# A delta-rule recurrence with a mixture of experts: U of the last two blocks in PSUM, the last tiles on two engines, other places for the chain's sums

**Profiler page.** The page is one execution under the profiler, slowest core; times in us unless marked ns, Lnnn a source line. Parts: engine busy times, 40 slices in busy tenths (PEclk is TensorE's granted clock), DMA queues, the critical chain, the costliest instruction groups (busy, mean ns, idle before and its releaser), DMA issues.

```text
span 2805.4 us, 35474 instructions
## 1 busy us (share of the span) xinstructions
PE 1991.2 (71%) x11430; PEld 1330.0 (47%) x11430; DVE 2612.6 (93%) x4243; ACT 1068.2 (38%) x2730; POOL 1113.9 (40%) x1132
## 2 busy tenths in 40 slices
PE   2979999999950338889997999789981545215442
PEld 1434665456620325646764677547750435204441
DVE  7289899999999996899999999999999999999994
ACT  4545334544110004445444544454442323222332
POOL 5141012201008761241114111321118898897776
PEclk9989999999975669999998999999995777557776
DMA  7459522322214773223322332223214544333432
GB/s 183 133 182 281 161 79 72 98 85 76 91 51 122 207 212 100 72 79 115 111 71 81 106 127 73 79 91 134 80 48 104 134 105 94 90 75 72 96 79 75
DMA packets 287202, 303.47 MB, mean 108 GB/s; under 512 B 31860, under 2 KB 264088, under 8 KB 282792
## 3 DMA queue, kind: packets, MB, share of 16 engines
q1 hardware_dynamic: 262440, 267.56, 31.2%
q0 software_dynamic: 24576, 33.64, 5.8%
HBM read 170.87 MB, written 130.24 MB: 107 GB/s over the span
## 4 chain that ended last, share of the span: by engine, by line
DVE 64%; PE 16%; issue 8%; DMA 7%; POOL 3%; ACT 1%; SPq 1%; POOLq 0%; ACTq 0%; DVEq 0%
DVE work L1472 9%; DVE d_ps L1463 9%; DVE work L1458 8%; DVE prod_q L1492 8%; PE t_ps L583 5%; PE h_ps L583 4%; DMA xs_scratch<-row_flat,posi 3%; PE q_ps L644 3%; DVE d_ps L1482 3%; DVE work L1467 2%; DMA row_flat<-xh_scratch 2%; DVE wu L1427 2%; DVE work L1423 2%; DVE work L1398 1%; DVE work L1335 1%
## 5 line engine op out<-in xcount | busy, mean ns | idle before, releaser
L644 PE MATMUL q_ps<-prod_q,ident 128*128 128x128 f32 x4096 | 570.0, 306 | 412.7 <-DVE prod_q L1492 323.5
L644 PEld LDWEIGHTS q_ps<-prod_q,ident 128*128 128x128 f32 x4096 | 551.8, 220 | 442.4 <-DVE prod_q L1492 338.8
L1122 POOL TENSOR_SCALAR svar<-ssq 128x1 f32<-128x1 f32 x156 | 83.2, 534 | 816.2 <-ACT xhl L904 814.5
L1472 DVE TENSOR_TENSOR work<-work 128x512 f32<-128x512 f32 x512 | 368.5, 720 | 0.6
L1463 DVE TENSOR_REDUCE d_ps<-work 128x32 f32<-128x512 f32 x512 | 351.5, 687 | 0.3
L1458 DVE TENSOR_TENSOR work<-d_ps,wu 128x512 f32<-128x512 f32 x512 | 351.5, 687 | 0.3
L1492 DVE TENSOR_TENSOR prod_q<-d_ps,qg 128x1024 f32<-128x1024 f32 x256 | 311.8, 1218 | 38.4 <-PE q_ps L644 38.4
L1477 DVE TENSOR_REDUCE delta<-work 128x128 f32<-128x512 f32 x512 | 346.3, 676 | 0.3
L730 PE MATMUL y_ps<-wp,passing 128*128 128x256 f32 x1248 | 309.2, 391 | 0.6 <-ACT passing L921 0.6
L1136 POOL DMA_INDIRECT row_flat<-ys_scratch,posi x128 | 245.7, 1919 | 52.7 <-DMA row_flat<-ys_scratch,posi 20.9
L583 PE MATMUL h_ps<-xT,wp 128*128 128x512 f16 x1152 | 263.3, 387 | 0.0
(11 more groups left out here) (228 smaller groups left out, 3424.8 us busy)
## 6 DMA issues: line engine op xcount, KB each, us to landing
qkv_scratch<-passing SPq DMA_DIRECT2D x96, 256.0 KB, 2.5
kqv<-qkv_scratch SPq DMA_DIRECT2D x24, 1024.0 KB, 8.7
xs_scratch<-zeros SPq DMA_DIRECT2D x39, 514.0 KB, 4.2
xT<-xs_scratch SPq DMA_DIRECT2D x39, 514.0 KB, 5.2
wp<-w_scratch SPq DMA_DIRECT2D x39, 512.0 KB
wp<-in_w SPq DMA_DIRECT2D x39, 512.0 KB
ys_scratch<-row_flat SPq DMA_DIRECT2D x78, 256.0 KB, 2.3
row_flat<-xh_scratch SPq DMA_DIRECT2D x128, 128.0 KB, 2.9
```

The source lines that it names most:

```text
L644: last = nc.tensor.matmul(q_ps[:, 0:QG * DH * CH].rearrange("p (k x) -> p k x", k=QG), ident[:, :], src[:, :, i, :], start=i == 0, stop=i ...
L1472: at_o[h] = step(V.tensor_tensor(po[h], kg[:, n, :, :].rearrange("p (o i) c -> p o i c", o=1).broadcast_to(JIC), bc_mid(uj[:, n, h * HJ:(h ...
```

**Old kernel.**

| what | value |
|---|---|
| median of 3 runs | 2813.03 us (2807.34 to 2813.52) |
| profiled execution, time and span | 2807.18 us, 2805.4 us |
| busy: VectorE, TensorE, GpSimd, ScalarE | 93%, 71%, 40%, 38% |
| chain that ended last, by engine | DVE 64%, PE 16%, issue 8%, DMA 7%, POOL 3% |
| L1472, mean of one, 1520 to 1760 us | 683 ns |
| L1472, mean of one, 2440 to 2740 us | 778 ns |

**Computes.**

```python
# per token: LayerNorm, then two branches, joined as out = x + s * silu(g)
xn = layernorm(x)                       # x: (8, 1024, 256)
# branch s: 16 heads of 16, a recurrence over 1024 tokens
def step(S, inp):
    qt, kt, vt, at, bt = inp
    v_hat = jnp.einsum('bij,bi->bj', S, kt)
    err = vt - v_hat
    S = at[:, None, None] * S + bt[:, None, None] * (kt[:, :, None] * err[:, None, :])
    o = jnp.einsum('bij,bi->bj', S, qt)
    return (S, o)
...
s = (O * lax.rsqrt(jnp.mean(O * O, -1) + EPS) * rms_w * gate) @ Wo
# branch g: 8 experts, top 2 per token, hidden 512, LayerNorm, exact GELU
h = gelu(layernorm(xn @ w1 + b1)); y = h @ w2 + b2
g = layernorm(sum_of_top2(y * weight) + xn)
```

**Change tried.** In blocks 6 and 7 (`BESIDE`) U is written to `u_now` in PSUM, used from there by `ku_prod`, and copied to `uj` for `finish`. Of the last 8 tiles GpSimd finishes four and VectorE the other four, and each gates one half. The groups of sums get other places: ten instead of seven among the row tiles, 42 instead of 40 done before the experts, one after the first hidden product, and earlier places behind that.

```diff
-Q_SCATTER = 40
-Q_ROWS = {29: 33, 34: 34, 39: 35, 44: 36, 49: 37, 54: 38, 59: 39}
-Q_HALVES = {1: 41, 2: 42, 3: 44, 4: 45, 5: 46, 6: 48, 17: 49, ..., 28: 64, 39: 65, ..., 74: 96}
-Q_TILES = {7: 97, 9: 98, ..., 27: 112, 38: 113, ..., 57: 127, 58: 128}
-G_STORE5, G_HEADS7, G_STORE6 = 1, 6, 30
+Q_SCATTER = 42
+Q_FIRST = 43
+Q_ROWS = {25: 33, 29: 34, 33: 35, 38: 36, 42: 37, 46: 38, 50: 39, 54: 40, 58: 41, 62: 42}
+Q_HALVES = {0: 44, 1: 45, 2: 46, 3: 48, 13: 49, ..., 25: 64, 36: 65, ..., 70: 96}
+Q_TILES = {4: 97, 5: 98, ..., 25: 112, 36: 113, ..., 56: 127, 57: 128}
+G_STORE5, G_HEADS7, G_STORE6 = 1, 3, 27
+SHARED = NG - HB
+BESIDE = 6
...
+        u_now = d_ps[:, DH * DH + DH * CH:DH * DH + 2 * DH * CH].rearrange("p (j c) -> p j c", j=DH)
...
             hidden(0)
+            queries(Q_FIRST)
...
-            for half in range(2):
-                gated(NB - 1, half)
-            for n in range(KEPT, NG):
+            gated(NB - 1, 0)
+            for n in range(KEPT, SHARED):
                 product(n)
...
+            def u_place(tau, n, h):
+                return (u_now if tau >= BESIDE else uj[:, n, :, :])[:, h * HJ:(h + 1) * HJ, :]
+
+            def keep_u(tau, n):
+                if tau >= BESIDE:
+                    chain_done(max(at_u))
+                    V.tensor_copy(uj[:, n, :, :], u_now).then_inc(s["u_kept"], 1)
+                    at_k[0] += 1
...
+            def second_half(tau, n, part):
                 if part == 0:
-                    ku_prod(n, 1)
+                    ku_prod(tau, n, 1)
+                    keep_u(tau, n)
...
+            V.tensor_tensor(og[:, 1, :, HT:], og[:, 1, :, HT:],
+                            oT_v[:, :, HB:, :].rearrange("p g b t -> p g (b t)"), ALU.mult).then_inc(s["og_last"], 1)
+            for n in range(SHARED, NG):
...
+                V.tensor_tensor(z_of(n), z_of(n), s_sb[:, n % RING, :], ALU.mult).then_inc(s["last_mul"], 1)
...
+                V.tensor_tensor(z_of(n), z_of(n), residual_of(n), ALU.add).then_inc(s["last_done"], 1)
```

More of the change, by code:

```diff
@@ L50 @@
      144: 30, 146: 32}
-Q_SCATTER = 40
-Q_ROWS = {29: 33, 34: 34, 39: 35, 44: 36, 49: 37, 54: 38, 59: 39}
[L53 to L61, removed]
-G_STORE5, G_HEADS7, G_STORE6 = 1, 6, 30
+Q_SCATTER = 42
+Q_FIRST = 43
+Q_ROWS = {25: 33, 29: 34, 33: 35, 38: 36, 42: 37, 46: 38, 50: 39, 54: 40, 58: 41, 62: 42}
+Q_HALVES = {0: 44, 1: 45, 2: 46, 3: 48, 13: 49, 14: 50, 15: 51, 16: 52, 17: 53, 18: 55, 19: 56, 20: 57, 21: 58, 22: 59, 23: 61, 24:
+     62, 25: 64, 36: 65, 37: 66, 38: 67, 39: 69, 40: 70, 41: 71, 42: 72, 43: 74, 44: 75, 45: 76, 46: 77, 47: 78, 48: 80, 59:
+     82, 60: 83, 61: 84, 62: 85, 63: 86, 64: 88, 65: 89, 66: 90, 67: 91, 68: 92, 69: 94, 70: 96}
+Q_LAST = {1: 97, 2: 98, 4: 99, 5: 100, 6: 101, 8: 102, 9: 103, 10: 104, 12: 105, 13: 106, 15: 107, 16: 108, 17: 109, 19: 110, 20:
+     111, 22: 112, 33: 113, 34: 114, 36: 115, 37: 116, 39: 117, 40: 118, 41: 119, 43: 120, 44: 121, 46: 122, 47: 123, 48:
+     124, 50: 125, 51: 126, 53: 127, 54: 128}
+Q_TILES = {4: 97, 5: 98, 7: 99, 8: 100, 9: 101, 11: 102, 12: 103, 13: 104, 15: 105, 16: 106, 18: 107, 19: 108, 20: 109, 22: 110,
+     23: 111, 25: 112, 36: 113, 37: 114, 39: 115, 40: 116, 42: 117, 43: 118, 44: 119, 46: 120, 47: 121, 49: 122, 50: 123, 51:
+     124, 53: 125, 54: 126, 56: 127, 57: 128}
+G_STORE5, G_HEADS7, G_STORE6 = 1, 3, 27
 KEPT = NG - B
+SHARED = NG - HB
+BESIDE = 6
 LN_EPS = 1e-5
@@ L255, in bass_delta_moe @@
         u_full u_free gd_ready stage_out0 stage_out1 stage_out2 stage_out3
-        heads_in heads_free prepared chain pq_full q_full q_free o_ready o_out
+        heads_in heads_free prepared chain u_kept pq_full q_full q_free o_ready o_out
         gmax gexp dgate sel_ready pre_full ddisp pos_ready et_ready
@@ L260, in bass_delta_moe @@
         fx_in0 fx_in1 fx_in2 fx_in3 fx_in4 fx_in5 fx_in6 fx_in7 ga0 ga1 ga2 ga3 ga4 ga5 ga6 ga7 fsum fneg fctr fsum2 fvar frstd z_norm fmul z_ready z_silu
-        og_in0 og_in1 oT_in og_done s_full s_free ax_in0 ax_in1 ax_in2 ax_in3 a_mul res_done out0 out1 out2 out3""".split()
+        og_in0 og_in1 oT_in og_done s_full s_free ax_in0 ax_in1 ax_in2 ax_in3 a_mul res_done og_last last_mul last_done out0 out1 out2 out3""".split()
         s = {n: sem(n) for n in names}
@@ L527, in out_store @@
             def out_store(g):
-                sp.wait_ge(s["res_done"], g + 1)
+                if g < SHARED:
+                    sp.wait_ge(s["res_done"], g + 1)
+                else:
+                    sp.wait_ge(s["last_done"], g - SHARED + 1)
                 sp.dma_start(tile_of(out, g), z_of(g)).then_inc(out_s[g % RING], 16)
@@ L571, in _ @@
             oT_load(NB - 1)
-            for g in range(KEPT, NG):
-                out_store(g)
+            for b in range(HB):
+                out_store(SHARED + b)
+                out_store(KEPT + b)
             for sl in range(RING):
@@ L752, in _ @@
                 tau, b = n // B, n % B
-                if b % HB == 0:
+                if n == SHARED:
+                    pe.wait_ge(s["og_last"], 1)
+                elif b % HB == 0:
                     pe.wait_ge(s["og_done"], tau * 2 + b // HB + 1)
@@ L942, in _ @@
             squares(0)
+            takes(Q_FIRST)
             for u in range(2 * TILES):
@@ L1463, in w_sum, with u_of, ku_prod @@
                 at_v[h] = step(V.tensor_reduce(vh[h], pw[h], AX, ALU.add))
-            def u_of(n, h):
+            at_k = [0]
+            def u_place(tau, n, h):
[5 more added lines that the diff above has]
+                    at_k[0] += 1
+            def u_of(tau, n, h):
                 chain_done(at_v[h])
-                at_u[h] = step(V.tensor_tensor(uj[:, n, h * HJ:(h + 1) * HJ, :],
+                dve.wait_ge(s["u_kept"], at_k[0])
+                at_u[h] = step(V.tensor_tensor(u_place(tau, n, h),
                                                wu[:, n, :, DH + h * HJ:DH + (h + 1) * HJ].rearrange("p c j -> p j c"), vh[h], ALU.subtract))
-            def ku_prod(n, h):
+            def ku_prod(tau, n, h):
                 chain_done(at_u[h])
                 at_o[h] = step(V.tensor_tensor(po[h], kg[:, n, :, :].rearrange("p (o i) c -> p o i c", o=1).broadcast_to(JIC),
-                                               bc_mid(uj[:, n, h * HJ:(h + 1) * HJ, :], DH), ALU.mult))
+                                               bc_mid(u_place(tau, n, h), DH), ALU.mult))
             def ku_sum(n, h):
@@ L1495, in q_prod @@
                 at_q[0] = c + 1
-            def second_half(n, part):
+            def second_half(tau, n, part):
                 if part == 0:
-                    ku_prod(n, 1)
+                    ku_prod(tau, n, 1)
+                    keep_u(tau, n)
                 elif part == 1:
@@ L1508, in chunk @@
                 if n > 0:
-                    second_half(n - 1, 0)
+                    second_half(tau, n - 1, 0)
                 w_sum(n, 0)
                 if n > 0:
-                    second_half(n - 1, 1)
-                u_of(n, 0)
+                    second_half(tau, n - 1, 1)
+                u_of(tau, n, 0)
                 if n > 0:
-                    second_half(n - 1, 2)
-                ku_prod(n, 0)
+                    second_half(tau, n - 1, 2)
+                ku_prod(tau, n, 0)
                 q_prod(tau, n)
@@ L1521, in chunk @@
                 next_state(n, 0)
-                u_of(n, 1)
+                u_of(tau, n, 1)
             def finish(tau):
                 for part in range(3):
-                    second_half(NCH - 1, part)
+                    second_half(tau, NCH - 1, part)
                 chain_done(cn[0])
+                if tau >= BESIDE:
+                    dve.wait_ge(s["u_kept"], at_k[0])
                 acc = wu_flat[:, 0:DH * TB].rearrange("p (n j c) -> p n j c", n=NCH, j=DH)
@@ L1573, in _ @@
                     dispatch()
+            dve.wait_ge(s["og_in1"], 16 * (NB // 2))
+            dve.wait_ge(s["oT_in"], 32 * NB)
+            V.tensor_tensor(og[:, 1, :, HT:], og[:, 1, :, HT:],
+                            oT_v[:, :, HB:, :].rearrange("p g b t -> p g (b t)"), ALU.mult).then_inc(s["og_last"], 1)
+            for n in range(SHARED, NG):
+                dve.wait_ge(s["z_silu"], n + 1)
+                dve.wait_ge(s["s_free"], n + 1)
+                V.tensor_tensor(z_of(n), z_of(n), s_sb[:, n % RING, :], ALU.mult).then_inc(s["last_mul"], 1)
+                dve.wait_ge(s["last_mul"], n - SHARED + 1)
+                dve.wait_ge(fx_in_s[n % FRING], 16 * (NG // FRING + 1))
+                V.tensor_tensor(z_of(n), z_of(n), residual_of(n), ALU.add).then_inc(s["last_done"], 1)
 def kernel(**inputs):
```

**Estimate beforehand.** VectorE's recurrence, busy 93% of the span, and the chain of waits behind it set the end. Gains of 20 + 8 + 3.5 + 4, about 35 us, less 2 for the last gather tiles, gave 2780 us, range 2758 to 2802.

**After the run.** New time over old: 0.9823, so faster.

| | before | after |
|---|---|---|
| median of 4 runs | 2813.05 us | 2762.73 us (2757.45 to 2765.38) |
| ratio, 95% interval | | 0.9823 (0.9804 to 0.9843), 50 us less |
| profiled execution, span | 2805.4 us | 2763.6 us |

The two profiled executions lie 41.8 us apart, less than the medians: the one of before is the fastest of its four runs and the one of after the slowest.

A forecast was written before the change was run, and what follows sets the result against it.

The forecast's parts named there:

- second term: Product with U beside GpSimd, blocks 6 and 7: 17.6 us of collisions won, 14 us of copies paid, net 3.5 us.
- The waits at the experts' beginning: VectorE's waits for sums (23.0 us) and copies (10.6 us): earlier groups remove about 20 and some 8 us.
- What the output tiles take back: Last tiles of the gather stage, in front of the last store, may partly hold VectorE's advance: 2 us taken off.
- The forecast's way to a slower kernel: Shifted places stop TensorE and ScalarE; experts and tiles 20 us late, copies 14 us: about 2825 us; slower 0.05.
- The shared last tiles: End of the kernel: last tiles shared by GpSimd and VectorE, products follow the sums to about 2797 us: 4 us.

**Why the prediction was right, and where its sizes were not.**

The measured median of 2762.73 us, 50 us less than before, lay inside the forecast range of 2758 to 2802, 17 us under the point of 2780. There are two main causes. VectorE lost two waits of together 33.6 us in block 2, as the sums of the chain got earlier places at the experts' beginning; with the new places alone the kernel took 21 us less. And the product with U, read from PSUM in the last two blocks, no longer collides with GpSimd, which with those places is worth 28 us. The range held although this second term was forecast at 3.5 us.

- **The waits at the experts' beginning.** The forecast saw a 23.0 us wait of VectorE for TensorE's sums and a 10.6 us wait for ScalarE's copies, and expected 20 and 8 us of them. Both vanished in whole: block 2 fell from 385.9 to 352.2 us. The 10.6 us wait lay at the end of block 2, whose last groups are now done after the fourth half-tile of the experts instead of the seventh. With new places up to there and the old ones behind, both waits were gone, but in its trace one wait of 26.0 us in block 3 took most of the gain back; in the median 14 us were left.
- **What the output tiles take back.** With the places alone the kernel took 0.9926 of before, 21 us less, not 33.6: block 7 grew from 340.5 to 348.2 us and the stretch behind it from 36.7 to 43.6. The forecast took off 2 us, for the last tiles of the gather stage that stand in front of the last store. That hold was there, but it grew by 5.9 us in the whole change and by 6.7 with the places alone. The slower product with U beside the output tiles, 14.0 us in blocks 6 and 7 with the places alone, was not in the sum.
- **The experts that finish late.** The forecast's way to a slower kernel was that shifted sums hold TensorE and ScalarE up, so that experts and tiles finish 20 us late. The experts did, though no run shows what delayed them: the first gather of the output tiles, which follows them, started at 2129.1 instead of 2103.4 us. The tiles did not: the last gather started at 2721.2 instead of 2759.6. The late start even helped, as it came behind most of block 6's preparation: from block 5's last product to block 6's first query product it took 72.3 instead of 82.4 us.
- **U in PSUM: the step that was mis-sized.** The forecast said 17.6 us of collisions won, 14 us of copies paid, net 3.5 us. The copies were put too high, and the collisions were sized for the wrong schedule. A copy lasts 217 ns, as estimated, but its neighbours overlap with it, and 31 chunks take 210.9 us with copies against 207.2 us without them beside a quiet GpSimd: 0.12 us each, 7.7 us in all. And the collisions were taken from the kernel before, 869 and 778 ns per product. Under the other parts of the change, with U left in SBUF, it took 1030 and 923 ns; in PSUM it took 677 in both blocks. That is 38.3 us won. The kernel with U in SBUF and all else changed took 0.9924 of before, against 0.9823: 28 us. With U in PSUM and all else as before it was 0.9959, 11 us: there the product fell from 869 and 778 to 677 and 678 ns, which is 18.7 us, close to the 17.6, less the copies. So the two parts strengthen each other: 21 and 11 us alone, 50 us with both and the shared tiles.
- **The shared last tiles.** 4 us were forecast. With all eight tiles left on GpSimd, the stretch behind block 7 took 43.0 instead of 40.5 us: 2.5 us. The two gates side by side are part of the difference to the forecast, as GpSimd's gate takes 3.42 us beside VectorE's and 2.34 without it.
- **The store behind the last tiles.** The output of block 7 was ready at 2725.8 us, but its store started at 2735.9, behind the SiLU of the last tile in the sync engine's order: a wait of 10.1 us, against 4.2 before. With the store moved ahead of the last residual loads, the stretch behind block 7 took 31.6 us in the trace, though the time, 0.9817 of before, does not stand out from the 0.9823 of the whole change. The longer hold ate the 2.5 us of the sharing and more, which is why the end of the trace is 3.8 us longer although its work is shorter.

That the product with U is the one that collides has a rule: the Trainium skill, page "SBUF — State Buffer", section "Who interferes with whom", says that a VectorE instruction with two SBUF inputs contends with a GpSimd instruction that reads SBUF, and one with at most one SBUF input outside the two-port modes does not. The traces agree: with two SBUF inputs the product took 1030 ns beside the output tiles, with one in PSUM 677.

What stays open is why the collisions grew with the new places. GpSimd's busy time between the first and the last chunk of block 6 hardly differs (187.6 of 219.9 us before, 199.2 of 230.4 us with U in SBUF and all else changed), and with only the beginning's places changed the product took 991 ns in block 6 but 777 in block 7. That it depends on how the two engines' instructions meet in time is a guess; no run took it apart.

**What to carry to other kernels.**

A stall of the bounding engine that comes from a place in another engine's queue is cheap to remove, but the advance can be lost again at later places that do not move with it. A collision between engines should be sized under the schedule that the change will make, not the one it leaves. An extra instruction in a dense chain is priced by the chain's period with and without it, not by its own duration.

**What the runs showed of the hardware.**

A copy of 64 elements from PSUM to SBUF lasted 217 ns, but with it a chunk of VectorE's chain was only 0.12 us longer. U written to PSUM instead of SBUF cost 205 instead of 195 ns for 32 elements, and the product that reads it took 677 ns, against 682 to 683 ns with both operands in SBUF beside a quiet GpSimd and a mean of 777 to 1030 ns per block beside the output tiles. GpSimd gains from the freed product as well: its product of the last stage (L1161 before, L1173 after) took a mean of 1511 ns beside block 6 with U in SBUF and 1344 with U in PSUM.
